# Attention of batches 0 and 1 ahead, with the recurrences, norms, keys and values of batches 2 and 3 done in pieces beside its units

## The chip, the cores and the metric

The kernel runs on one core of one Trainium2 chip. The metric is the device time of one execution in microseconds, the median over several runs. The core has five engines with an instruction queue each: PE (TensorE, matrix products and transposes), DVE (VectorE), ACT (ScalarE), POOL (GpSimd) and SP (SyncE, which here only issues DMAs). Each works through its queue in order, and semaphores tie them together.

## The reference, cut to what matters

There are four batches of 256 tokens with 256 channels. The first layer mixes each token with the result of a recurrence in both directions, then runs attention (16 query heads, 4 key and value heads, head size 128, causal, rotary) and a mixture of experts; a second layer follows that the change leaves alone.

```
ratio[b] = ((nf + nb - ekv + euk*v) / max(df + db - ek + euk, 1e-8)) * (0.8 + 0.2*tf[b])   # nf, nb, df, db: scans over 256 tokens
x0[b]    = ratio[b] * sigmoid(x[b])
h[b]     = rmsnorm(x0[b]) * ln_w
q, k, v  = h @ wq, h @ wk, h @ wv ;  q, k = rope(q), rope(k)
x1       = x0 + softmax(mask(q @ k.T / sqrt(128))) @ v @ wo
h2       = rmsnorm(x1) * ff_ln_w  -> router, experts, second layer
```

## The kernel before

The order on every engine is written out by hand. The kernel has these stages around the change.

**Front.** For each of the four batches in turn VectorE runs `mixing_ratio(b)`: eight scans of 256 elements (lines 1146 and 1148), two sums of 1,024 elements (1157, 1159), a clamp, a reciprocal of 512 elements (1162) and a product (1165). GpSimd and ScalarE prepare its inputs (`recurrence_inputs`, `exponentials_of_batch`). TensorE transposes the ratio (`ratio_transposes`), VectorE multiplies it by the sigmoid (`first_input`, giving x0), ScalarE takes squares, GpSimd the inverse root (`rstd`), ScalarE normalises into xn, and TensorE transposes that (`hidden_transposes`). ScalarE and VectorE split it into a high and a low half in float16 (`hidden_high`, `hidden_low`). Each matrix product later is three products of such halves (`split_products`, line 422). The weights are split in the same way (`split_high`, `low_lanes`).

**Keys and values.** When all four batches are there, TensorE does 12 dummy products (`keep_clock`), then eight rounds: a key head's projection for a pair of batches (512 columns), and the values of one tile of 128 tokens. A rotation costs a product with cosines on VectorE (`rope`), a swap of halves in two copies on ScalarE (`swap_halves`), a product with sines and a sum on GpSimd (`rope_sum`, `rotated`); for keys VectorE does the product with sines (`times_sin`).

**Attention.** A unit is one query head for one pair of batches; units 0 to 15 are batches 0 and 1, units 16 to 31 batches 2 and 3. Step u does the projection of unit u, the scores of unit u-2, the exponentials of unit u-3, the transposes of the probabilities of unit u-4, the weighted values of unit u-5 and the output product of unit u-6, so 32 units take 38 steps (LAG is 6). The scores bank `sc2` and the transposes bank `pt2` are single: the scores of a unit wait for the row maxima of the one before, its transposes for the low half (`pT_low`) of the one before. From step 6 on the projection also has one bank only, `pb[0]`, since `pb[1]` and `pw` gather the output product. In steps 0 to 3 the output weights are split by ScalarE and VectorE (`wo_high`, `wo_low`).

After the attention come the residual, the second norm, the router, the experts and the second layer.

## Time and profile before

| | us |
|---|---|
| median of 3 runs | 656.7 (656.42 to 658.42) |
| profiled execution, its time | 657.72 |
| profiled execution, its span | 655.9 |
| busy in the span: PE, DVE, ACT, POOL | 518.6, 512.0, 357.5, 260.7 |

A line of the instructions in order of time gives the start in us from the span's beginning, the duration of the group in us, the engine, the line of the kernel, the operation, what it writes and reads, the shape, and how many instructions were merged. In square brackets stands how long the engine was idle before it and which instruction released it. The duration of a product counts until its result is written, so that of two that follow each other the durations overlap; the distance of the starts is what a product costs TensorE. The granted clock is TensorE's, 1.00 being full.

### The profile page before, as it was taken

The numbers are of one execution on the slowest core, as the hardware profiler recorded it, in microseconds if no ns is written. First come the engines' busy times: TensorE is split into PE (matmuls) and PEld (weight loads), VectorE is DVE, ScalarE is ACT, GpSimd is POOL, SyncE is SP. The second block draws the span as 40 slices with busy tenths as digits, with TensorE's granted clock in tenths as the row PEclk, the third lists the DMA queues.
The fourth block names the chain that finished last, engine by engine and source line by source line (L and its number), as shares of the span: only waits on it lengthen the run. The fifth ranks groups of instructions, "written<-read, shape, count | busy, mean of one in ns | idle before, by whom it ended". The sixth has DMA issues, their size and how long they took to land.

```text
span 655.9 us, 9463 instructions
## 1 busy us (share of the span) xinstructions
PE 518.6 (79%) x3103; PEld 351.0 (54%) x3103; DVE 512.0 (78%) x973; ACT 357.5 (55%) x760; POOL 260.7 (40%) x212
## 2 busy tenths in 40 slices
PE   2011298689999999998389979999999999566775
PEld 1000133368888788887235656656655666433453
DVE  4999868688888888874609859888889689469993
ACT  3226235777777778774034363744563455437671
POOL 4465014754444445422381486460271320170011
PEclk9999999899999999999579998999999999968797
DMA  9200003050000000000931662081526010030000
GB/s 269 113 0 0 0 1 128 1 169 2 0 2 1 1 1 17 17 1 33 306 107 33 211 204 49 9 248 38 184 69 201 16 33 17 20 105 20 9 25 32
DMA packets 28363, 44.24 MB, mean 67 GB/s; under 512 B 4795, under 2 KB 21435, under 8 KB 28059
## 3 DMA queue, kind: packets, MB, share of 16 engines
q1 hardware_dynamic: 20843, 31.43, 14.5%
q0 software_dynamic: 3072, 8.14, 5.2%
q10 hardware_dynamic: 4400, 4.06, 1.8%
q8 instruction: 26, 0.43, 0.3%
q14 instruction: 22, 0.18, 0.1%
HBM read 38.51 MB, written 5.12 MB: 67 GB/s over the span
## 4 chain that ended last, share of the span: by engine, by line
PE 50%; DVE 30%; issue 6%; ACT 6%; POOL 4%; DMA 2%; DVEq 0%; SPq 0%; ACTq 0%; POOLq 0%; PEldq 0%
PE pw L422 9%; PE pb L422 8%; PE pb L611 8%; PE sc L463 5%; PE sc L611 5%; PE po L422 4%; PE pt L474 3%; DVE areg L1162 2%; DVE areg L1148 2%; DVE areg L1146 2%; PE pt L620 2%; POOL breg L1737 1%; DVE areg L1509 1%; DVE rs L1564 1%; DVE areg L1159 1%
## 5 line engine op out<-in xcount | busy, mean ns | idle before, releaser
L611 PE MATMUL pb<-wreg,areg 128*128 x184 | 85.3, 607 | 0.8 <-ACT areg L962 0.8
L1709 POOL TENSOR_TENSOR breg<-breg,con 128x512 f32<-128x512 f32 x32 | 40.7, 1272 | 80.2 <-ACT breg L861 80.2
L422 PE MATMUL pw<-areg 128*128 128x256 f16 x406 | 57.6, 276 | 10.1 <-DVE areg L1517 10.1
L611 PE MATMUL sc<-wreg,areg 128*128 x184 | 63.2, 486 | 0.0
L422 PE MATMUL pb<-areg,wreg 128*128 128x512 f16 x240 | 58.9, 382 | 2.0 <-ACT breg L861 1.9
L869 ACT ACTIVATE breg<-breg,mx 128x128 f32<-128x128 f32 (+1 forms) x128 | 56.5, 445 | 1.6 <-DVE mx L1270 1.6
L611 PEld LDWEIGHTS pb<-wreg,areg 128*128 128x128 f32 x184 | 34.2, 196 | 36.1 <-issue 35.5
L463 PE MATMUL sc<-areg,breg 128*128 128x128 f32 (+1 forms) x256 | 48.7, 334 | 5.5 <-DVE mx L1270 4.3
L422 PEld LDWEIGHTS pw<-areg 128*128 128x128 f16 x406 | 39.6, 99 | 19.9 <-DVE areg L1517 13.8
L1704 POOL TENSOR_TENSOR breg<-breg 128x512 f32<-128x512 f32 x32 | 44.5, 1390 | 4.5
L463 PEld LDWEIGHTS sc<-areg,breg 128*128 128x128 f32 x256 | 38.8, 194 | 13.2 <-POOL breg L1704 4.2
L1751 POOL DMA_INDIRECT areg<-h_dram,row_ids x23 | 31.4, 1366 | 35.3 <-PE po L603 22.5
L878 ACT CAST breg<-pt 128x768 f16<-128x768 f32 x32 | 25.6, 799 | 33.6 <-PE pt L474 33.6
L996 ACT ACTIVATE areg<-pb 128x512 f32<-128x512 f32 x23 | 13.8, 599 | 53.6 <-PE pb L611 53.5
L611 PEld LDWEIGHTS sc<-wreg,areg 128*128 128x128 f32 x184 | 33.2, 190 | 18.3
L399 PE MATMUL sc<-con,areg 128*128 128x128 f32 x16 | 4.5, 434 | 46.0 <-DVE areg L1165 46.0
L974 ACT ACTIVATE areg<-wreg 128x1792 f16 x23 | 39.6, 1723 | 0.4 <-issue 0.4
L1270 DVE CUSTOM_DVE_ANT_0 breg<-sc,con 128x128 f32<-128x128 f32 (+1 forms) x128 | 38.0, 353 | 2.1 <-issue 0.8
L1503 DVE TENSOR_TENSOR areg<-areg,pb 128x512 f32<-128x512 f32 x23 | 15.7, 683 | 30.6 <-ACT areg L996 21.4
L1219 DVE TENSOR_TENSOR breg<-pb,con 128x512 f32<-128x512 f32 x40 | 27.5, 687 | 14.4 <-PE pb L422 11.8
L422 PE MATMUL po<-breg,areg 128*128 128x256 f16 (+1 forms) x384 | 36.9, 246 | 0.3 <-DVE areg L1281 0.3
L422 PEld LDWEIGHTS pb<-areg,wreg 128*128 128x128 f16 x240 | 22.5, 99 | 27.2 <-ACT breg L861 3.4
(249 smaller groups left out, 1311.5 us busy)
## 6 DMA issues: line engine op xcount, KB each, us to landing
wreg<-in_L_ffn_w SPq DMA_DIRECT2D x24, 896.0 KB, 8.2
ys_dram<-areg ACTq DMA_DIRECT2D x23, 128.0 KB, 2.1
wreg<-in_L_ffn_wq SPq DMA_DIRECT2D x1, 2048.0 KB, 9.4
wreg<-in_L_ffn_wo SPq DMA_DIRECT2D x1, 2048.0 KB, 8.1
areg<-in_fside_BxSxS ACTq DMA_DIRECT2D x4, 256.0 KB, 5.2
x_in<-in_x SPq DMA_DIRECT2D x4, 256.0 KB, 4.2
h_dram<-areg SPq DMA_DIRECT2D x8, 128.0 KB, 1.7
out_dram<-areg SPq DMA_DIRECT2D x8, 128.0 KB, 1.7
```

The costliest lines, as they stand in the source:

```text
L422: last = nc.tensor.matmul(bank, w(a), m(b), start=first and k == 0, stop=final and k == 2)
L463: last = nc.tensor.matmul(sc2[:, b, o:o + w], qr[:, buf, b * S + qb * P:b * S + (qb + 1) * P], kT[:, kv, pair * PAIR + b * S:pair * PAIR + ...
L474: last = nc.tensor.transpose(pt2[:, b, k * P:(k + 1) * P], pr[:, buf, b, k * P:(k + 1) * P], ident)
L611: last = nc.tensor.matmul(bank, xsT[:, parity, c * P:(c + 1) * P], wreg[:, bass.ds(base + (m * C + c) * FF + lo, w)], start=c == 0, stop=c ...
L869: last = nc.scalar.activation(pr[:, parity, b, o:o + w], pr[:, parity, b, o:o + w], ACT.Exp, bias=mx[:, parity, k:k + 1], scale=-1.0, accu ...
L878: nc.scalar.copy(pT[:, parity, 0], pt2[:, :, 0:BLK]).then_inc(s["pThi_done"], 1)
L974: nc.scalar.activation(w2s[parity][0].rearrange("p c n -> p (c n)"), wreg[:, bass.ds((e % RING) * WEXP + 2 * C * FF, FC * D)], ACT.Copy, s ...
L1219: V.tensor_tensor(t1[:, parity, :].rearrange("p (b n) -> p b n", b=2), bank[:, :].rearrange("p (b n) -> p b n", b=2), rope_cos.rearrange(" ...
L1270: last = V.tensor_tensor_reduce(out=pr[:, parity, b, o:o + w], in0=sc2[:, b, o:o + w], in1=mask[:, o:o + w], scale=-SCALE, scalar=3e38, op ...
L1704: G.tensor_tensor(dst, t1[:, parity, :], t2[:, parity, :], ALU.add).then_inc(s["radd_done"], 1)
L1709: G.tensor_tensor(t2[:, parity, :].rearrange("p (b n) -> p b n", b=2), t2[:, parity, :].rearrange("p (b n) -> p b n", b=2), rope_sin.rearr ...
L1751: G.indirect_dma_start(out=xs[n % 4], out_offset=None, in_=h2_dram[:, :], in_offset=bass.IndirectOffsetOnAxis(ap=row_ids[:, n:n + 1], axis ...
```

## The change

The front on VectorE, TensorE and ScalarE now does batches 0 and 1 only; then four keys and four values of these, and the attention steps begin. `HEADS` lists what is projected in each of 36 steps: 32 query heads and, at steps 14, 16, 18 and 19, the keys of batches 2 and 3 with one tile of their values each. Units keep their lags from the step of their query, so there are 42 steps and holes in the pipeline behind the four key steps.

The recurrence of batch 2 is cut into eight pieces: four pairs of scans run in the four key rounds, the other four in steps 0 to 3. Batch 3's eight pieces run in steps 4 to 7, two a step. The splitting of the low halves of the query weights is cut into four groups of heads, one in front of the key rounds and three in steps 0 to 2, and the output weights move to steps 5, 8, 11 and 14. The transposes of ratio and hidden rows of batches 2 and 3 are done in halves in the unused quarter of the banks `sc2` and `pt2` (steps 4, 5, 8, 9 and 8, 9, 12, 13); squares, inverse roots and normalising are in steps 6, 7, 10 and 11. ScalarE splits all high halves of the weights before batch 0's squares, and takes batch 3's exponentials behind batch 1's high half. All products with sines are on GpSimd. The sigmoid is written over x, so x is loaded a second time during the attention; xn and the squares have a place of their own. Parts of the diff that say the same (semaphore names, the second of two like helpers) are left out.

```diff
 LAG = 6
+FIRST = 2
+HEADS = tuple([("q", u) for u in range(14)] + [("k", 4), ("q", 14), ("k", 5), ("q", 15), ("k", 6), ("k", 7)] + [("q", u) for u in range(16, QU)])
+STEP_OF = {u: t for t, (kind, u) in enumerate(HEADS) if kind == "q"}
+UNIT_AT = {t: u for u, t in STEP_OF.items()}
+STEPS = len(HEADS) + LAG
+TURN = STEP_OF[H - 1] + LAG + 1
+RATIO_AT = {4: (2, 0), 5: (2, 1), 8: (3, 0), 9: (3, 1)}
+HIDDEN_AT = {8: (2, 0), 9: (2, 1), 12: (3, 0), 13: (3, 1)}
+HIDDEN_UNIT = {part: UNIT_AT[at - 4] for at, part in HIDDEN_AT.items()}
+OUT_WEIGHTS_AT = {5: 0, 8: 1, 11: 2, 14: 3}
 SCALE = float(HD) ** -0.5
...
+        xn = cut(w_up, 0, 512)
+        square = cut(w_up, 512, TT * D).rearrange("p (i n) -> p i n", i=TT)
 
...
 
-            sp.wait_ge(s["qkvhi_done"], 1)
-            sp.wait_ge(s["qkvlo_done"], 2)
+            sp.wait_ge(s["qkvhi_done"], 2)
+            sp.wait_ge(s["qkvlo_done"], 5)
             sp.dma_start(stage_wo, t["L0_ffn_wo"].rearrange("(h p) n -> p h n", p=P)).then_inc(s["wo_in"], 16)
+
+            sp.wait_ge(s["x0_ready"], B)
+            for b in range(B):
+                sp.dma_start(x_in[:, b].rearrange("p (i d) -> p i d", i=TT), tokens(t["x"], b)).then_inc(s_x[b], 16)
 
...
+            def ratio_half(b, i):
+
+                pe.wait_ge(s["ratT_ready"], b + 1)
+                pe.wait_ge(s["x0_ready"], b)
+                if i == 1:
+                    pe.wait_ge(s["x0h_ready"], b - FIRST + 1)
+                for c in range(C):
+                    last = nc.tensor.transpose(sc2[:, c, BLK:BLK + P], cond_buf[0][4][:, c * S + i * P:c * S + (i + 1) * P], ident)
+                last.then_inc(s["rath_done" if i == 0 else "rat_done"], 1)
...
+            def head(at):
+
+                kind, n = head_at(at)
+                r = KVH + at
+                pe.wait_ge(s["swap_done"], r - 1 if r < KVH + LAG else r)
+                if at >= 1 and head_at(at - 1)[0] == "k":
+                    pe.wait_ge(s["vlo_done"], head_at(at - 1)[1] + 1)
+                if kind == "k":
+                    pe.wait_ge(s["hlo_done"], B)
+                    pe.wait_ge(s["hi_done"], B)
+                    proj(None, head_bank(r), H * HD + (n - KVH) * HD, 1)
+                else:
+                    if n < H and n % 4 == 0:
+                        pe.wait_ge(s["qkvlo_done"], 2 + n // 4)
+                    proj(None, head_bank(r), (n % H) * HD, n // H)
+
+            def step(at):
+                kind, n = head_at(at)
+                if kind:
+                    head(at)
+                if at == 1:
+                    pe.wait_ge(s["vlo_done"], KVH)
+                if at in (1, 2):
                     keep_clock(pw[:, :], 4)
-                if within(u, 2):
-                    scores(u - 2, parity)
-                if within(u, 4):
-                    prob_transposes(u - 4, parity)
-                if within(u, 5):
-                    weighted_values(u - 5, 1 - parity)
-                if within(u, 6):
-                    project_out(u - 6)
-
-            pe.wait_ge(s["zeros_ready"], 2)
-            pe.wait_ge(s["x0_ready"], B)
+                if at - 1 in RATIO_AT:
+                    b, i = RATIO_AT[at - 1]
+                    pe.wait_ge(s["x0h_ready" if i == 0 else "x0_ready"], b - FIRST + 1 if i == 0 else b + 1)
+                u = unit_at(at, 2)
+                if u is not None:
+                    scores(u, u % 2, RATIO_AT.get(at))
+                if at - 1 in HIDDEN_AT:
+                    b, i = HIDDEN_AT[at - 1]
+                    pe.wait_ge(s["hloh_done" if i == 0 else "hlo_done"], b - FIRST + 1 if i == 0 else b + 1)
+                u = unit_at(at, 4)
+                if u is not None:
+                    prob_transposes(u, u % 2, HIDDEN_AT.get(at))
+                u = unit_at(at, 5)
+                if u is not None:
+                    weighted_values(u, u % 2)
+                u = unit_at(at, 6)
+                if u is not None:
+                    project_out(u)
+                if kind == "k":
+                    pe.wait_ge(s["swap_done"], KVH + at + 1)
+                    value_products(n, pb[0])
+
             attention_steps(step)
 
...
+            split_high(H, H + KVH)
+            nc.scalar.activation(qkv16[:, 0, :, 20 * HD:], stage[:, :, 20 * HD:], ACT.Copy, scale=WS).then_inc(s["qkvhi_done"], 1)
+            split_high(0, H).then_inc(s["qkvhi_done"], 1)
             act.wait_ge(s["norm_in"], 48)
-            for b in range(B):
-                squares(b)
-                if b >= 1:
-                    hidden_high(b - 1)
-                normalise_rows(b)
-                if b + 2 < B:
-                    exponentials_of_batch(b + 2, b % 2, cond_buf[0])
-                if b == 1:
-                    split_high()
-            hidden_high(B - 1)
-
+            squares(0)
+            normalise_rows(0)
+            exponentials_of_batch(2, 0, cond_buf[0])
+            hidden_high(0)
+            squares(1)
+            normalise_rows(1)
+            hidden_high(1)
+            exponentials_of_batch(3, 1, cond_buf[0])
 
             HH = HD // 2
...
+            def step(at):
+                kind, n = head_at(at)
+                u = unit_at(at, 3)
+                if u is not None:
+                    exponentials(u, u % 2)
+                if at in HIDDEN_AT:
+                    hidden_high_half(*HIDDEN_AT[at])
+                u = unit_at(at, 4)
+                if u is not None:
+                    pT_high(u, u % 2)
+                if kind:
+                    swap_halves(KVH + at, head_bank(KVH + at), at % 2)
+                u = unit_at(at, 5)
+                if u is not None:
+                    o_high(u)
+                if at in OUT_WEIGHTS_AT:
+                    wo_high(OUT_WEIGHTS_AT[at])
+                if kind == "k":
+                    value_high(n, pb[0])
+                if at in (6, 10):
+                    squares((at - 6) // 4 + FIRST)
+                if at in (7, 11):
+                    normalise_rows((at - 7) // 4 + FIRST)
+                if TURN + 1 <= at < TURN + 5:
+                    squares_of_tile(at - TURN - 1)
 
             attention_steps(step)
...
+            def first_recurrence_pieces(b):
+                E2, U2, fwd, bwd, rat = cond_buf[0]
+
+                def scan_pair(c, k):
+                    a = decay[:, 0, c, b:b + 1].to_broadcast([P, S])
+                    cols = slice(c * S, (c + 1) * S)
+                    if (c, k) == (0, 0):
+                        dve.wait_ge(s["e_ready"], b + 1)
+                    src = E2[:, b % 2, k, cols]
...
+                def divide():
+                    link(invert(1))
+                    dve.wait_ge(s["rat_done"], b)
+                    V.scalar_tensor_tensor(rat, fwd[:, 0, :], tf[:, 5, b:b + 1], bwd[:, 1, :], ALU.mult, ALU.mult)\
+                        .then_inc(s["ratT_ready"], 1)
+
+                return [lambda: scan_pair(0, 0), lambda: scan_pair(0, 1), lambda: scan_pair(1, 0), lambda: scan_pair(1, 1),
+                        add, add_bonus, lambda: invert(0), divide]
+
+            mixing_ratio(0)
+            clamp_keys(2)
+            first_input(0)
+            mixing_ratio(1)
+            clamp_keys(3)
+            first_input(1)
+            hidden_low(0)
             dve.wait_ge(s["con_in"], 16)
 
...
+            def query_low(g):
+
+                if g == 0:
+                    dve.wait_ge(s["qkvhi_done"], 2)
+                for c in range(C):
+                    for q in range(2):
+                        last = low_lanes(c, q, 4 * g, 4 * g + 4)
+                last.then_inc(s["qkvlo_done"], 1)
+
+            query_low(0)
+            hidden_low(1)
 
...
+            for n in range(KVH + 1):
+                if n < KVH:
                     rope(n, pb[n % 2], n % 2)
...
-                    if n == 2 * C - 1:
-                        last.then_inc(s["qkvlo_done"], 1)
+                    v_low(n - 1, (po, pw)[(n - 1) % 2])
+
+            beside = {0: (lambda: query_low(1), p2[4]), 1: (lambda: query_low(2), p2[5]), 2: (lambda: query_low(3), p2[6]), 3: (p2[7],),
+                      4: (p3[0], p3[1]), 5: (p3[2], p3[3]), 6: (p3[4], p3[5]), 7: (p3[6], p3[7])}
 
...
+            def step(at):
+                kind, n = head_at(at)
+                if kind:
+                    rope(KVH + at, head_bank(KVH + at), at % 2)
+                if at == TURN:
                     residual(0, 0)
                     residual(0, 1)
-                if within(u, 3):
-                    normalise(u - 3, 1 - parity)
-                if within(u, 2):
-                    row_max(u - 2, parity)
-                if within(u, 4):
-                    pT_low(u - 4, parity)
-                if within(u, 5):
-                    o_low(u - 5)
-                if u < 4:
-                    wo_low(u)
-                if H + LAG + 3 <= u < H + LAG + 7:
-                    second_norm(u - H - LAG - 3)
+                u = unit_at(at, 3)
+                if u is not None:
+                    normalise(u, u % 2)
+                u = unit_at(at, 2)
+                if u is not None:
+                    row_max(u, u % 2)
+                if at in RATIO_AT:
+                    first_half(*RATIO_AT[at])
+                u = unit_at(at, 4)
+                if u is not None:
+                    pT_low(u, u % 2)
+                if at in HIDDEN_AT:
+                    hidden_low_half(*HIDDEN_AT[at])
+                u = unit_at(at, 5)
+                if u is not None:
+                    o_low(u)
+                if at in OUT_WEIGHTS_AT:
+                    wo_low(OUT_WEIGHTS_AT[at])
+                if kind == "k":
+                    v_low(n, pb[0])
+                for piece in beside.get(at, ()):
+                    piece()
+                if TURN + 3 <= at < TURN + 7:
+                    second_norm(at - TURN - 3)
 
             attention_steps(step)
...
-            for b in range(B):
-                if b + 1 < B:
-                    recurrence_inputs(0, b + 1)
+            recurrence_inputs(0, 1)
+
+            def first_rstd(b):
                 pool.wait_ge(s["ssq_ready"], b + 1)
                 rstd(TT * b, TT, s["rstd_ready"])
 
+            first_rstd(0)
+            recurrence_inputs(0, 2)
+            first_rstd(1)
+            recurrence_inputs(0, 3)
...
-            def rope_sum(n, parity):
+            def rope_sum(n, parity, dst, u=None):
 
                 pool.wait_ge(s["swap_done"], n + 1)
                 G.tensor_tensor(t2[:, parity, :].rearrange("p (b n) -> p b n", b=2), t2[:, parity, :].rearrange("p (b n) -> p b n", b=2),
                                 rope_sin.rearrange("p (a n) -> p a n", a=1).to_broadcast([P, 2, S]), ALU.mult).then_inc(s["sin_done"], 1)
-                if n >= KU + 2:
...
-                rotated(n, n % 2, kT[:, n % KVH, n // KVH * PAIR:(n // KVH + 1) * PAIR])
+            for n in range(KVH):
+                rope_sum(n, n % 2, keys_of(n))
```

## Rows read from the trace of the kernel before

**Rows 1.** Stages: us, busy (instructions) of PE PEld DVE ACT POOL, PEclk, DMA, GB/s

```profile
48.90:81.67 32.77, 5.37 (x20) 3.71 (x21) 29.74 (x39) 14.71 (x31) 10.83 (x11) 1.00 0.00 0
...
110.58:144.40 33.82, 26.36 (x148) 16.54 (x146) 26.71 (x72) 24.84 (x59) 21.58 (x15) 0.95 0.25 82
144.40:283.40 139.00, 138.85 (x1098) 112.95 (x1096) 117.44 (x356) 108.05 (x307) 65.59 (x54) 1.00 0.02 5
```

**Rows 2.** TensorE in order of time, one full step: start, duration, line, operands

```profile
205.56 1.46 PE L422 MATMUL pb<-areg,wreg 128*128 128x512 f16 x6
206.85 1.47 PE L463 MATMUL sc<-areg,breg 128*128 128x128 f32 x8
208.16 0.82 PE L474 MATMUL pt<-con,breg 128*128 128x128 f32 x6
208.82 1.15 PE L422 MATMUL po<-breg,areg 128*128 128x256 f16 x12
209.81 0.82 PE L422 MATMUL pb<-wreg,areg 128*128 128x256 f16 x6
...
211.12 1.46 PE L422 MATMUL pb<-areg,wreg 128*128 128x512 f16 x6
```

**Rows 3.** TensorE in order of time, hidden transposes, first products, first scores

```profile
52.16 1.11 PE L410 MATMUL pt<-con,areg 128*128 128x128 f32 x4 [5.19 <-ACT areg L829]
...
80.76 1.11 PE L410 MATMUL pt<-con,areg 128*128 128x128 f32 x4 [3.79 <-ACT areg L829]
...
86.79 1.49 PE L422 MATMUL pb<-areg,wreg 128*128 128x512 f16 x6
...
119.26 1.58 PE L463 MATMUL sc<-areg,breg 128*128 128x128 f32 x8 [1.22 <-POOL breg L1704]
...
124.17 2.70 PE L463 MATMUL sc<-areg,breg 128*128 128x128 f32 x8 [2.04 <-DVE mx L1270]
```

**Rows 4.** VectorE in order of time, a slow sum, key weights, a value's low half

```profile
22.89 3.26 DVE L1159 TENSOR_TENSOR areg<-areg 128x1024 f32<-128x1024 f32 x1
...
80.26 1.42 DVE L1203 SCALAR_TENSOR_TENSOR wreg<-wreg 128x256 f16<-128x256 f32 x4
...
92.11 0.68 DVE L1234 TENSOR_TENSOR areg<-po,areg 128x512 f16<-128x512 f32 x1
```

**Rows 5.** ScalarE in order of time, squares, batch 3's exponential, a swap copy

```profile
32.85 0.42 ACT L819 ACTIVATE breg<-x 128x256 f32<-128x256 f32 x1 [9.00 <-DVE x L1172]
...
52.02 0.61 ACT L778 ACTIVATE areg<-areg 128x512 f32<-128x512 f32 x1
...
89.04 0.58 ACT L860 COPY breg<-pb 64x512 f32<-64x512 f32 x1 [6.29 <-DVE breg L1219]
```

**Rows 6.** GpSimd in order of time, recurrence inputs and a rotated query

```profile
21.86 3.21 POOL L1692 TENSOR_TENSOR areg<-areg 128x1024 f32<-128x1024 f32 x1
...
59.06 2.37 POOL L1692 TENSOR_TENSOR areg<-areg 128x1024 f32<-128x1024 f32 x1
...
134.14 1.27 POOL L1709 TENSOR_TENSOR breg<-breg,con 128x512 f32<-128x512 f32 x1 [2.19 <-ACT breg L861]
135.56 1.27 POOL L1704 TENSOR_TENSOR breg<-breg 128x512 f32<-128x512 f32 x1
```

**Rows 7.** VectorE in order of time, the recurrence of batch 3

```profile
63.90 0.68 DVE L1146 TENSOR_TENSOR_SCAN areg<-decay,areg 128x256 f32<-128x256 f32 x1
...
68.69 1.22 DVE L1157 TENSOR_TENSOR areg<-areg 128x1024 f32<-128x1024 f32 x1
69.94 1.22 DVE L1159 TENSOR_TENSOR areg<-areg 128x1024 f32<-128x1024 f32 x1
...
71.66 3.35 DVE L1162 RECIPROCAL areg<-areg 128x512 f32<-128x512 f32 x1
75.05 0.75 DVE L1165 SCALAR_TENSOR_TENSOR areg<-areg,tf 128x512 f32<-128x512 f32 x1
```

**Rows 8.** A stretch of the ramp, with the columns of rows 1

```profile
124.00:126.00 2.00, 1.83 (x7) 1.68 (x8) 0.79 (x3) 1.98 (x7) 1.66 (x2) 0.60 0.00 0
```

More of the change, by code:

```diff
@@ L344, in attention_steps @@
         def attention_steps(step):
-            for u in range(QU + LAG):
-                step(u, u % 2)
+            for at in range(STEPS):
+                step(at)
         def side_pieces(ratio, weight, down):
@@ L471, in prob_transposes @@
                     pe.wait_ge(s["pTlo_done"], u)
+                if hidden:
+                    hidden_half(*hidden)
                 for b in range(2):
@@ L884, in o_high, with value_high @@
                 nc.scalar.copy(oT[:, u % 2, 0, :], po[:, :]).then_inc(s["ohi_done"], 1)
-            for n in range(KU):
+            def value_high(n, bank):
+                act.wait_ge(s["v_done"], n + 1)
+                nc.scalar.copy(v16[:, 0, n, :], bank[:, :]).then_inc(s["vhi_done"], 1)
+            for n in range(KVH):
                 swap_halves(n, pb[n % 2], n % 2)
-                act.wait_ge(s["v_done"], n + 1)
-                nc.scalar.copy(v16[:, 0, n, :], (po, pw)[n % 2][:, :]).then_inc(s["vhi_done"], 1)
+                value_high(n, (po, pw)[n % 2])
             def wo_high(u):
@@ new lines, in hidden_low_half @@
+            def hidden_low_half(b, i):
+                dve.wait_ge(s["hih_done" if i == 0 else "hi_done"], b - FIRST + 1 if i == 0 else b + 1)
+                cols = slice(b * S + i * P, b * S + (i + 1) * P)
+                for c in range(C):
+                    last = V.scalar_tensor_tensor(hT[:, 1, c, cols], pt2[:, c, BLK:BLK + P], wln[:, c:c + 1], hT[:, 0, c, cols],
+                                                  ALU.mult, ALU.subtract)
+                last.then_inc(s["hloh_done" if i == 0 else "hlo_done"], 1)
@@ L1710, in rope_sum, with keys_of @@
                                 rope_sin.rearrange("p (a n) -> p a n", a=1).to_broadcast([P, 2, S]), ALU.mult).then_inc(s["sin_done"], 1)
-                if n >= KU + 2:
-                    pool.wait_ge(s["score_done"], n - KU - 1)
-                rotated(n, parity, qr[:, parity, :])
+                if u is not None and u >= 2:
+                    pool.wait_ge(s["score_done"], u - 1)
+                rotated(n, parity, dst)
+            def keys_of(n):
+                return kT[:, n % KVH, n // KVH * PAIR:(n // KVH + 1) * PAIR]
             pool.wait_ge(s["con_in"], 16)
-            for n in range(KU):
-                rotated(n, n % 2, kT[:, n % KVH, n // KVH * PAIR:(n // KVH + 1) * PAIR])
+            for n in range(KVH):
+                rope_sum(n, n % 2, keys_of(n))
             def second_rstd(i):
@@ L1721, in second_rstd, with step @@
                 rstd(i, 2, s["rstd2_ready"])
-            def step(u, parity):
-                if within(u, 0):
-                    rope_sum(KU + u, parity)
-                if u in (H + LAG + 2, H + LAG + 4):
-                    second_rstd(u - H - LAG - 2)
+            def step(at):
+                kind, n = head_at(at)
+                if kind == "q":
+                    rope_sum(KVH + at, at % 2, qr[:, n % 2, :], n)
+                elif kind == "k":
+                    rope_sum(KVH + at, at % 2, keys_of(n))
+                if at in (6, 10):
+                    first_rstd((at - 6) // 4 + FIRST)
+                if at in (TURN + 2, TURN + 4):
+                    second_rstd(at - TURN - 2)
             attention_steps(step)
```

154 lines of the change are left out of this document (76 added, 78 removed).

## The prediction

> **What bounds the kernel now.** I read the busy time by stage first, then each engine's instructions in order of time. Until 81.67 us VectorE sets the pace: in the stage that holds the recurrences of batches 2 and 3 it is busy 29.74 of 32.77 us, TensorE only 5.37 [rows 1]. Then come the keys and values, a ramp of seven attention steps, and 25 full steps in 139.00 us, 5.56 us each, with TensorE busy for 138.85 of them [rows 1]. One full step on TensorE is a projection 1.29, scores 1.31, transposes 0.66, weighted values 0.99, output 1.31 (distances of the starts) [rows 2]; VectorE is busy 117.44 / 25 = 4.70 us of it, of which some is one instruction's end drawn over the next one's start; I take 4.5. So early on TensorE idles for VectorE, later VectorE has 1 us spare a step. The change trades one against the other, and the question is what the trade costs.
>
> **The change part by part.**
>
> *Earlier start.* The transposes of batch 3's hidden rows start at 80.76 and the first key product at 86.79, 6.03 us later: the pipeline of dummy products stands between [rows 3]. Now batch 1's transposes release them; they start at 52.16 [rows 3], so the first key product comes at 52.16 + 6.03 = 58.2. VectorE's work before it (low half of batch 0 0.9, keys 1.4 [rows 4], values 1.2, first query heads 1.4, low half of batch 1 0.9) starts at 48.9 and ends near 55, under the dummy products. ScalarE's split of all weights, moved ahead, is near 7 us (by a 256-column pass of 0.42 and a copy of 512 columns of 0.58) in front of batch 0's squares, where ScalarE waited 9.00 us for VectorE [rows 5]: costed at nothing. Had the weights landed 3 us later, that would come out as delay.
>
> *GpSimd is late next.* ScalarE's exponential of batch 3's keys started at 52.02 [rows 5]; now it stands behind the high half of batch 1, so at 52.16 + 1.11 + 0.8 (two passes of 256 columns) = 54.1, 2.1 us later. GpSimd's inputs of batch 3 ended at 59.06 + 2.37 = 61.4 [rows 6], now 63.5, and the sine products, moved from VectorE to GpSimd, are queued behind them. A round there is a product and a sum: 1.42 from start to start, then 1.27 and a semaphore, 2.8 us [rows 6]. Four keys and the first query: 63.5 + 5 x 2.8 = 77.5, when the first scores may start, against 119.26 [rows 3]. VectorE's scans of batch 2 (1.2 a round) have room in these rounds.
>
> *VectorE in steps 0 to 7.* Rotating query 0 needs the sum of key 2, 63.5 + 3 x 2.8 = 71.9; I take 72.1. The pieces, by batch 3's rows [rows 7]: eight scans 68.69 - 63.90 = 4.8, so a pair 1.2; the add 1.25; bonus and clamp 71.66 - 69.94 = 1.7; the inverse 3.35, halved 1.7; the ratio 0.75. A query_low is like the keys' four passes, 1.4 [rows 4]; a half of x0 0.4; wo_low 1.25. The attention part alone is 0.6, 0.6, 1.7, 2.9, 3.8 in steps 0 to 4 and 4.5 from 5 on. Steps:
> 0: 0.6 + 1.4 + 1.25 = 3.25; 1: 0.6 + 1.4 + 1.7 = 3.7; 2: 1.7 + 1.4 + 1.7 = 4.8; 3: 2.9 + 1.7 + 0.75 = 5.35; 4: 3.8 + 0.4 + 2.4 = 6.6; 5: 4.5 + 0.4 + 1.25 + 2.4 = 8.55; 6: 4.5 + 1.25 + 1.7 = 7.45; 7: 4.5 + 3.4 + 0.75 = 8.65.
> Sum 48.35. TensorE's part of a step is at most 5.56, so VectorE sets steps 3 to 7.
>
> *GpSimd against VectorE.* A pass of 1,024 elements took 1.22 us with GpSimd idle (69.94) and 3.26 beside GpSimd's 3.21 us one [rows 4, 6, 7], so a piece in which both inputs are in SBUF can cost between 0 and 2.0 more. From step 3 on GpSimd's two operations lie behind the rotation and the swap, about 2 to 4.6 us into the step, and the pieces come after 4.5: little meets. In steps 0 to 2 GpSimd is busy without a gap, with some four long passes beside it. I take 0.5 for each, 2.0. The Trainium skill ("SBUF — State Buffer", Who interferes with whom) calls the shared port pair an exclusive lock that makes the second one wait out the other's whole instruction; the 3.26 agrees, and applied to every piece it is a rival below.
>
> So step 7 ends on VectorE at 72.1 + 48.35 + 2.0 = 122.5.
>
> *Steps 8 to 13.* The ratio of batch 3 is ready only at the end of step 7, and the scores of step 8 are queued behind its transposes on TensorE. From there: ratio half 0.5, scores 1.31, hidden half 0.5, transposes 0.66, values 0.99, output 1.31 = 5.3; 0.3 for the swap; step 9 5.56 + 1.0; step 10 5.56: 17.7, to 140.2. Before, step 11 began at 144.4 + 4 x 5.56 = 166.6: 26.4 ahead. In step 11 ScalarE has its usual 4.5 (108.05 / 25 = 4.3 busy [rows 1], and semaphores) plus a quarter of the output weights (1,024 columns, about 1.1) and the normalising 0.9 (two passes of 256), so 6.5; steps 12 and 13 carry hidden halves, 6.1. 18.7 against 16.7: 24.4 ahead.
>
> *Keys and values 4 to 7.* On TensorE that now has no slack, 4 x (1.29 + 1.30) = 10.4: 14.0 ahead. They add a wait: the value products are last in a step and share the one bank with the next projection, which waits for ScalarE's copy (0.58 as in [rows 5]), VectorE's subtraction (0.68 [rows 4]) and three semaphores. 1.3 is the least; with ScalarE's wo_high and VectorE's wo_low in front, as in step 14, 1.1 + 1.25 more. I take 1.65, since only step 14 has those in front: 6.6. 7.4 ahead.
>
> *Thin steps.* The four key turns leave holes; step 20 has only 1.29 + 0.99 of products, yet the next projection needs this one's swap: 1.3 + 0.7 + 1.2 (two copies of 0.58 [rows 5]) + 0.2 = 3.4. That is 1.1 and in step 21 0.1. The idle 139.00 - 138.85 = 0.15 of the full steps, before the turn to pair 1, goes. 7.4 - 1.2 + 0.15 = 6.35.
>
> *At nothing:* the second load of x by SP (one MB; DMA is idle in the attention), expert 0's weights, now sent after step 14, still more than 100 us before use, and the tail, which is as before. If x came late only GpSimd's xsum far behind would wait.
>
> The sum on the profiled run: span 655.9 - 6.4 = 649.5, its own time 657.7 - 6.4 = 651.3 (it was 1.0 over the median). Against the median of 656.7: **650.3 us**, 647 to 653 for this case.
>
> **Rivals.**
> *The overlap works better* (645): no contention (+2.0), waits of 1.3 at the values (+1.4), step 11 not held by ScalarE (+0.9), thin steps free (+1.2): up to 5.5 more. For it: much of VectorE's spare 1 us is hidden in order; against: each of these terms has a row.
> *The clock falls* (656): at 124 us, after a 2.04 us gap, the granted clock was 0.60 [rows 8], between the levels 1.2 and 2.4 GHz, and scores took 2.70 instead of 1.58 [rows 3]; with the projection behind them, slow in the same way, I count 2.1 us a fall. In steps 5 to 7 TensorE has gaps of near 3.6 us (its last output ends 6.9 us into VectorE's 8.6, the next projection starts 1.9 into the next). I cost it at nothing because TensorE has 3 us of slack exactly there; if three falls show, 6.3 goes. The Trainium skill ("TensorE: Matmul & The Clock Gate", What's actually happening) says that throttled is the default state and activity releases it, which speaks against this change.
> *The value wait is long* (656.5): 1.65 + 1.7 in each of four steps, if ScalarE's copy and VectorE's subtraction come behind their step's other work every time. No gain is left.
> *The port* (662, the slower side): steps 0 to 7 hold 15 long two-input passes (8 scans, 4 adds, 2 ratios, 1 wo_low) and GpSimd 16 operations. If each pass loses 0.9, 13.5 instead of 2.0, the sum is -5.1. It decides from (6.4 + 2.0) / 15 = 0.56 each. For it 3.26 against 1.22; against it the order inside a step.
> That the change does nothing is excluded: each engine's order is written out.
>
> **How the numbers follow.** Forecast 0.45, better overlap 0.22, clock 0.11, value wait 0.10, port 0.12. A change within 0.3% (654.7 to 658.7) can't be told from none. Faster: 0.45 + 0.22 + 0.04 of the clock + 0.02 of the value wait = 0.73; same: 0.07 + 0.08 = 0.15; slower 0.12. The range leaves out the port and the best of the overlap: 644 to 657.
>
> **What would show it.** The first key product at 58.2, the first scores near 77.6, VectorE busy over 95% from 72 to 122, TensorE without a gap from step 9 on but for four gaps of about 1.65 behind the value products and one near step 20; the attention's end some 6.4 us earlier. It would be wrong if adds and scans in steps 0 to 7 take 2 us and more, if the granted clock is under 0.9 behind step 8, or if the value gaps are over 3 us.

## The result and the profile after

The changed kernel takes 673.0 us in the median of 8 runs (672.5 to 675.2) against 656.65 (655.6 to 658.8) for the kernel before: a ratio of 1.0249, with an interval of 1.0229 to 1.0269. The forecast was 650.3, faster. It is slower by 2.5%.

The stages first, in the columns of [rows 1]. The cuts lie at the first key product, at the end of the early keys and values, at the projection of step 10, and in front of the late keys, which the thin steps follow.

```profile
58.98:74.90 15.92, 12.97 (x53) 5.41 (x52) 13.26 (x14) 6.98 (x12) 13.69 (x9) 0.89 0.01 2
74.90:147.78 72.88, 49.26 (x288) 34.28 (x286) 66.32 (x145) 36.54 (x101) 29.81 (x22) 0.88 0.09 30
147.78:167.00 19.22, 18.71 (x143) 14.78 (x144) 17.80 (x52) 17.48 (x52) 10.00 (x10) 1.00 0.18 55
167.00:230.00 63.00, 52.23 (x371) 37.23 (x370) 39.02 (x100) 36.05 (x91) 25.69 (x21) 0.97 0.13 45
```

From 74.90 to 147.78 VectorE is busy for 66.32 of 72.88 us: it sets the pace for longer than it did in the front it was taken from. From 167 to 230 nothing is full, neither TensorE (52.23 of 63.00) nor VectorE (39.02): there the steps are set by waits. TensorE in order of time shows where; these are the lines that answer to [rows 3], then the ratio's transposes of step 4 and of step 8, and one key step.

```profile
53.05 1.12 PE L425 MATMUL pt<-con,w_up 128*128 128x128 f32 x4 [5.27 <-ACT w_up L901]
...
58.98 1.46 PE L457 MATMUL pb<-areg,wreg 128*128 128x512 f16 x6
...
81.18 1.58 PE L504 MATMUL sc<-areg,breg 128*128 128x128 f32 x8 [0.70 <-POOL breg L1871]
...
99.31 0.66 PE L440 MATMUL sc<-con,areg 128*128 128x128 f32 x2 [5.99 <-DVE areg L1328]
99.76 2.77 PE L504 MATMUL sc<-areg,breg 128*128 128x128 f32 x8
...
134.69 0.66 PE L440 MATMUL sc<-con,areg 128*128 128x128 f32 x2 [5.30 <-DVE areg L1328]
135.14 2.57 PE L504 MATMUL sc<-areg,breg 128*128 128x128 f32 x8
...
177.70 1.46 PE L457 MATMUL pb<-wreg,areg 128*128 128x512 f16 x6
182.12 2.72 PE L457 MATMUL pb<-areg,wreg 128*128 128x512 f16 x6 [2.96 <-DVE areg L1384]
```

The first scores are 38.1 us earlier than before (81.18 against 119.26), where the forecast had 41.7. What follows ate it. I follow the lead over the kernel before by its projections. Step 11 began at 166.6 before and begins at 153.35 now: 13.3 us ahead, where the forecast had 26.4. The last projection began at 278.58 before (step 31) and begins at 293.96 now (step 35): 15.4 us behind. What comes after it lasts 377.3 us before and 378.4 now, so -13.3 + 28.7 + 1.1 = 16.5 us, the difference of the two spans (655.9 and 672.4).

### The profile page after: what moved, and what is told of

Read it like the earlier page. It is cut to its first block, busy times and chain, and to the rows that moved or that the text cites. A ratio compares the mean times of both kernels' runs of the same rounds, so it can differ in the third digit from the quotient of the medians.

```text
span 672.4 us, 9520 instructions
## 1 busy us (share of the span) xinstructions
PE 524.2 (78%) x3103; PEld 353.0 (52%) x3103; DVE 518.4 (77%) x985; ACT 357.7 (53%) x768; POOL 271.4 (40%) x220
## 4 chain that ended last, share of the span: by engine, by line
PE 46%; DVE 31%; ACT 8%; issue 7%; POOL 4%; DMA 2%; SPq 0%; ACTq 0%; DVEq 0%; POOLq 0%; PEldq 0%
PE pb L457 8%; PE pb L683 8%; PE pw L457 8%; PE sc L504 5%; PE sc L683 5%; PE po L457 3%; PE pt L517 3%; PE pt L692 1%; POOL breg L1913 1%; DVE areg L1671 1%; DVE rs L1726 1%; DVE breg L1419 1%; DVE wreg L1352 1%; DVE areg L1308 1%; ACT breg L943 1%
## 5 line engine op out<-in xcount | busy, mean ns | idle before, releaser
L1876 POOL TENSOR_TENSOR breg<-breg,con 128x512 f32<-128x512 f32 x40 | 53.4, 1335 | 121.1 <-ACT breg L943 121.1
L457 PE MATMUL pb<-areg,wreg 128*128 128x512 f16 x240 | 61.6, 396 | 21.8 <-ACT breg L943 14.2
L504 PE MATMUL sc<-areg,breg 128*128 128x128 f32 (+1 forms) x256 | 52.1, 351 | 4.2 <-DVE mx L1419 3.5
L960 ACT CAST breg<-pt 128x768 f16<-128x768 f32 x32 | 25.5, 798 | 41.9 <-PE pt L517 41.9
L504 PEld LDWEIGHTS sc<-areg,breg 128*128 128x128 f32 x256 | 41.4, 208 | 11.4 <-POOL breg L1871 4.8
L1419 DVE CUSTOM_DVE_ANT_0 breg<-sc,con 128x128 f32<-128x128 f32 (+1 forms) x128 | 38.1, 353 | 9.0 <-PE pt L517 6.3
L1871 POOL TENSOR_TENSOR breg<-breg 128x512 f32<-128x512 f32 x32 | 41.4, 1293 | 4.5
L1378 DVE TENSOR_TENSOR breg<-pb,con 128x512 f32<-128x512 f32 x40 | 27.4, 685 | 20.3 <-PE pb L457 20.2
L942 ACT COPY breg<-pb 64x512 f32<-64x512 f32 x40 | 23.3, 583 | 30.7 <-DVE breg L1378 30.1
```

The source lines that it names most:

```text
L457: last = nc.tensor.matmul(bank, w(a), m(b), start=first and k == 0, stop=final and k == 2)
L504: last = nc.tensor.matmul(sc2[:, b, o:o + w], qr[:, buf, b * S + qb * P:b * S + (qb + 1) * P], kT[:, kv, pair * PAIR + b * S:pair * PAIR + ...
L942: nc.scalar.copy(t2[0:HH, parity, :], bank[HH:HD, :])
L960: nc.scalar.copy(pT[:, parity, 0], pt2[:, :, 0:BLK]).then_inc(s["pThi_done"], 1)
L1378: V.tensor_tensor(t1[:, parity, :].rearrange("p (b n) -> p b n", b=2), bank[:, :].rearrange("p (b n) -> p b n", b=2), rope_cos.rearrange(" ...
L1419: last = V.tensor_tensor_reduce(out=pr[:, parity, b, o:o + w], in0=sc2[:, b, o:o + w], in1=mask[:, o:o + w], scale=-SCALE, scalar=3e38, op ...
```

## The experiments

Each kernel ran beside the kernel before on the same chip. Since the start of the first key product moves by up to 2 us from one execution to another (57.0 to 59.0), I also compare the distance from it to the last projection: 235.0 us in the changed kernel. This distance comes from one profiled execution of each kernel, so it needs cutting into stages to show what an edit did. The table gives the stages in us, by the starts of VectorE's rotations (L1378 in the changed kernel) and of TensorE's projections; the remaining 44.48 us up to the last projection are the same in all.

| kernel | first key product to rotation of query 0 | to rotation of step 8 | to projection of step 11 | to step 14 | to step 20 | to step 27 |
|---|---|---|---|---|---|---|
| changed | 17.22 | 58.15 | 19.00 | 18.79 | 44.82 | 32.52 |
| e4 | 15.25 | 58.08 | 19.73 | 18.67 | 45.01 | 32.51 |
| e11 | 14.78 | 42.78 | 17.74 | 18.68 | 45.01 | 32.53 |
| e3 | 18.12 | 50.73 | 20.03 | 18.78 | 43.33 | 32.51 |
| e1 | 18.09 | 56.30 | 19.32 | 18.10 | 40.84 | 29.59 |
| e2 | 17.12 | 56.48 | 18.87 | 18.10 | 38.58 | 29.58 |
| e5 | 18.78 | 49.23 | 19.49 | 18.10 | 38.58 | 29.59 |
| e6 | 19.61 | 46.83 | 14.40 | 16.90 | 39.48 | 33.67 |
| e7 | 19.42 | 47.68 | 18.08 | 18.10 | 38.58 | 29.58 |

Behind step 11 kernels with the same order agree within 0.2 us, but for 1.5 us of lower clock in step 15 that e3 doesn't have, so differences there are the edits'. In front of it up to 1.3 us, and in step 8 up to 1.4 us (12.96 to 14.37), come and go where nothing was edited: in step 8 it is how long the lower clock lasts.

**e4: three pairs of scans left out of the key rounds.** The lines `p2[n]()` for n = 0, 1, 2 are taken out, so part of batch 2's recurrence isn't computed.

```diff
                     rope(n, pb[n % 2], n % 2)
-                    p2[n]()
+                    if n == 3:
+                        p2[n]()
```

> Leaves out three of batch 2's four pairs of scans, those in key rounds 0 to 2 (part of the recurrence isn't computed). Port theory: GpSimd's products and sums in the rounds go from 1.5 to 1.7 us back to 1.27, VectorE's last scans of 2.8 and 1.7 us are gone, and the first scores come at 77 to 78 us in place of 81.2. Rival (GpSimd's late start, behind batch 3's recurrence inputs, is all of it): first scores at 80.5 or later, products and sums still over 1.5.

It took 668.5 us, and the first scores came at 78.10, 3.1 us earlier; 0.8 of that is an earlier first key product. GpSimd in order of time with the VectorE scans beside it, first of the changed kernel, then GpSimd of this one (L1876 and L1877 are the products with sines, L1871 and L1872 the sums, L1308 a scan):

```profile
64.12 1.66 POOL L1876 TENSOR_TENSOR breg<-breg,con 128x512 f32<-128x512 f32 x1
65.86 1.52 POOL L1871 TENSOR_TENSOR areg<-breg 128x512 f32<-128x512 f32 x1
66.25 1.68 DVE L1308 TENSOR_TENSOR_SCAN areg<-decay,areg 128x256 f32<-128x256 f32 x1
67.34 1.65 POOL L1876 TENSOR_TENSOR breg<-breg,con 128x512 f32<-128x512 f32 x1
69.07 1.69 POOL L1871 TENSOR_TENSOR areg<-breg 128x512 f32<-128x512 f32 x1
69.63 1.68 DVE L1308 TENSOR_TENSOR_SCAN areg<-decay,areg 128x256 f32<-128x256 f32 x1
```

```profile
63.58 1.27 POOL L1877 TENSOR_TENSOR breg<-breg,con 128x512 f32<-128x512 f32 x1
64.93 1.26 POOL L1872 TENSOR_TENSOR areg<-breg 128x512 f32<-128x512 f32 x1
66.15 1.27 POOL L1877 TENSOR_TENSOR breg<-breg,con 128x512 f32<-128x512 f32 x1
67.50 1.27 POOL L1872 TENSOR_TENSOR areg<-breg 128x512 f32<-128x512 f32 x1
```

Without scans beside them the same operations are back at 1.27 us, and beside the one pair of scans that this run keeps they take 1.53 and 1.65. So the two engines do hold each other up, at 0.25 to 0.4 us for each GpSimd operation. VectorE loses more: both scans above end 0.55 us behind the end of the GpSimd operation beside them (67.93 against 67.38, 71.31 against 70.76), as if they had stood still until then. TensorE pays for it: the value's low half (`v_low`) stands behind the scans on VectorE, so the third value product waited 2.95 us for it (68.57), and the products behind ran at a lower clock (0.60 on average from 68.5 to 72.8). Without the scans that wait is gone. The port theory holds in the key rounds, at 2.2 us for the first scores. The Trainium skill ("SBUF — State Buffer", Who interferes with whom) says that a VectorE instruction with two inputs in SBUF contends with a GpSimd instruction that reads SBUF, under an exclusive lock; this run agrees.

**e11: the pieces left out.** The scans, the first sum and the reciprocals of batches 2 and 3 are gone (their ratio isn't computed); waits, the second sum and the last product stay.

> The changed kernel without the scans, the first sum and the reciprocals of batches 2 and 3 (work left out: their ratio is not computed). In steps 0 to 7 these lasted 18 us on VectorE. If VectorE's sum of work sets these steps, as the prediction's step said: the rotation of step 8 comes 15 us or more earlier, and the whole is near 657. Rival (the steps are set by what TensorE waits for, ratio, swap and the low clock, whatever VectorE has to do): 8 us or less.

It took 652.4 us. The rotation of step 8 starts at 114.70, against 134.35 in the changed kernel; 1.8 us of that is an earlier first key product, so the pieces cost 17.8 us up to there, 2.4 in the key rounds and 15.4 in steps 0 to 7. VectorE's work does set steps 0 to 7, and the rival falls. Of the 27.8 us by which the first key product is earlier than in the kernel before, the pieces take back 17.8.

**e3: the splitting of the query weights in front of the key rounds.**

```diff
             query_low(0)
             hidden_low(1)
+            for g in range(1, 4):
+                query_low(g)
...
-            beside = {0: (lambda: query_low(1), p2[4]), 1: (lambda: query_low(2), p2[5]), 2: (lambda: query_low(3), p2[6]), 3: (p2[7],),
+            beside = {0: (p2[4],), 1: (p2[5],), 2: (p2[6],), 3: (p2[7],),
```

> Only change against the changed kernel: query_low 1 to 3 stand on VectorE behind hidden_low(1), where it waits 4.5 us for the first key product, not in attention steps 0 to 2. There they took 3.21, 1.42 and 3.58 us. Port theory (the pieces of steps 0 to 2 cost VectorE what they last, and more beside GpSimd): the rotation of step 8 comes 5 to 8 us earlier and the time is 666. Rival (steps 0 to 3 are paced by GpSimd's sums and the ratio, not by VectorE's length): 0 to 2 us, 671 to 673.

667.3 us, ratio 1.0129 (1.0105 to 1.0154), and 228.0 us from first key product to last projection, 7.0 less. Steps 0 to 7 are 7.4 us shorter: the port theory holds. VectorE's lines of the changed kernel show what such a piece cost in steps 0 and 2, where four passes took 1.42 us in the front. In step 1, between 81.13 and 84.22, where GpSimd stood idle, they took 1.42 too. The last two lines are scans of step 4:

```profile
52.88 1.42 DVE L1352 SCALAR_TENSOR_TENSOR wreg<-wreg 128x256 f16<-128x256 f32 x4
...
76.80 3.21 DVE L1352 SCALAR_TENSOR_TENSOR wreg<-wreg 128x256 f16<-128x256 f32 x4
79.93 2.28 DVE L1314 TENSOR_TENSOR areg<-areg 128x1024 f32<-128x1024 f32 x1
...
88.56 3.58 DVE L1352 SCALAR_TENSOR_TENSOR wreg<-wreg 128x256 f16<-128x256 f32 x4
...
106.09 1.44 DVE L1307 TENSOR_TENSOR_SCAN areg<-decay,areg 128x256 f32<-128x256 f32 x1
107.45 1.69 DVE L1308 TENSOR_TENSOR_SCAN areg<-decay,areg 128x256 f32<-128x256 f32 x1
```

**e1: the swap ahead of the copy of the probabilities on ScalarE.**

```diff
                     exponentials(u, u % 2)
+                if kind:
+                    swap_halves(KVH + at, head_bank(KVH + at), at % 2)
                 if at in HIDDEN_AT:
                     hidden_high_half(*HIDDEN_AT[at])
                 u = unit_at(at, 4)
                 if u is not None:
                     pT_high(u, u % 2)
-                if kind:
-                    swap_halves(KVH + at, head_bank(KVH + at), at % 2)
```

> ScalarE does swap_halves ahead of hidden_high_half and pT_high in each attention step. Theory A (the swap is queued behind the copy of the probabilities, which waits for TensorE's transposes; so a step can't be shorter than projection + scores + transposes + 0.8 + 1.2): the waits of the projections for the swap shrink, 0.3 to 0.8 us in steps 9, 10, 13 and 14, 0.7 to 2 us in steps 21, 24, 25 and 26, together some 5 us; 668 us against the changed kernel's 673. Rival (these steps are held by VectorE's rotation or residual, not by ScalarE's order): under 1 us, 672 to 673.

662.5 us, ratio 1.0063 (1.0043 to 1.0082), and 226.7 us of distance, 8.3 less: more than either theory. Step 24 on ScalarE, of the changed kernel and of this one (L960 is the copy, L942 and L943 the swap):

```profile
235.90 0.80 ACT L960 CAST breg<-pt 128x768 f16<-128x768 f32 x1 [0.86 <-PE pt L517]
236.72 0.58 ACT L942 COPY breg<-pb 64x512 f32<-64x512 f32 x1
237.32 0.58 ACT L943 COPY breg<-pb 64x512 f32<-64x512 f32 x1
```

```profile
226.97 0.58 ACT L942 COPY breg<-pb 64x512 f32<-64x512 f32 x1
227.56 0.58 ACT L943 COPY breg<-pb 64x512 f32<-64x512 f32 x1
228.16 0.80 ACT L960 CAST breg<-pt 128x768 f16<-128x768 f32 x1
```

The projections of steps 24 and 25 are 5.5 us apart in the first (232.44, 237.95), 3.8 in the second (224.37, 228.19). Steps 20 to 26 are 2.9 us shorter, steps 11 to 13 by 0.7. The surplus over the expected 5 us has two sources. One is in steps 14 and 15, 1.5 us each: with the swap done earlier, ScalarE and VectorE are in time with the output weights, the wait behind the value products is 1.66 us (175.62 to 177.28) in place of 3.1, and the projection behind it no longer takes 2.72 us. This second half need not be the edit's: in e3 the wait is as long as in the changed kernel (2.96 us) and the projection takes 1.46. The other is in step 4: with the swap earlier, GpSimd's product with sines starts at 99.51 in place of 105.71 and is over when VectorE's four scans begin, which then take 2.3 us in place of 4.1:

```profile
104.88 0.68 DVE L1307 TENSOR_TENSOR_SCAN areg<-decay,areg 128x256 f32<-128x256 f32 x1
105.47 0.67 DVE L1308 TENSOR_TENSOR_SCAN areg<-decay,areg 128x256 f32<-128x256 f32 x1
```

**e2: e1, and the value products ahead of the output products,** so that these cover the copy and the subtraction.

> As the run before, and in the key steps the value products stand ahead of the output products, which then cover the copy and the subtraction. If the waits behind the value products (3.1, 1.65, 1.6, 1.7 us in the changed kernel, and the low clock after the first) are wholly this chain: 6 to 8 us less than the run before, 661. Rival (VectorE is late in these steps anyway, with wo_low and the low half of the output in front of v_low): 2 us less, 666.

662.3 us, ratio 1.0057 (1.0038 to 1.0076), which by time is e1's; the distance is 223.2 us, 3.5 less. Of this 2.3 us lie in steps 14 to 19, where the edit is; the rest lies in front of step 11, where nothing was edited. The waits behind the value products are gone or 0.3 us at most but for the first (1.13), but in two of the key steps a wait for the swap, 0.34 and 1.0 us, now stands in front of them. The effect is near the rival's 2 us and far from the theory's 6 to 8: the value products were waited for, but covering them does not win the whole wait.

**e5: e2 and e3 together.**

> The edits of e2 and e3 together: swap first, value products ahead of the output products, query_low 1 to 3 in front of the key rounds. The two parts lie in different steps (0 to 2, and 9 and later), so the theory expects the gains to add: e2 took 11 us off, e3 5.7, so 656, level with the kernel before. If both gains come from one and the same slack: 660 or more.

655.6 us, ratio 0.9965 (0.994 to 0.999), distance 218.2. From 235.0, e2's 11.8 and e3's 7.0 would give 216.2: the gains add but for 2 us, of which 1.5 is the lower clock of step 15, counted in both. This version is already a little faster than the kernel before.

**e6: e5, with ratio and hidden halves one step later.**

```diff
-HEADS = tuple([("q", u) for u in range(14)] + [("k", 4), ("q", 14), ("k", 5), ("q", 15), ("k", 6), ("k", 7)] + [("q", u) for u in range(16, QU)])
+HEADS = tuple([("q", u) for u in range(15)] + [("k", 4), ("q", 15), ("k", 5), ("k", 6), ("k", 7)] + [("q", u) for u in range(16, QU)])
...
-RATIO_AT = {4: (2, 0), 5: (2, 1), 8: (3, 0), 9: (3, 1)}
-HIDDEN_AT = {8: (2, 0), 9: (2, 1), 12: (3, 0), 13: (3, 1)}
+RATIO_AT = {5: (2, 0), 6: (2, 1), 9: (3, 0), 10: (3, 1)}
+HIDDEN_AT = {9: (2, 0), 10: (2, 1), 13: (3, 0), 14: (3, 1)}
```

> e5 with the halves of ratio and hidden rows one step later (5, 6, 9, 10 and 9, 10, 13, 14), squares and normalising too, and the first of the late keys at step 15 in place of 14. Theory: in the changed kernel the scores of steps 4 and 8 stand on TensorE behind the ratio's transposes, which wait for the last piece of VectorE's step before (6.0 and 5.3 us idle, then a low clock and 3 us of idle VectorE); a step later the ratio is long there, so 3 to 5 us less than e5. Rival (VectorE's sum of work sets these steps whatever TensorE waits for): under 1 us.

652.3 us, ratio 0.9911 (0.9883 to 0.9939), distance 215.4, 2.8 less than e5. That small sum hides a large gain and a large loss. Steps 0 to 7 are 2.4 us shorter, the stretch from there to step 11 5.1 and steps 11 to 13 1.2: the wait of 5.3 us in step 8 is gone, and the theory holds. But steps 20 to 26 are 4.1 us longer, nearly all of it in step 24, which lasts 8.2 us for e5's 3.8. The late keys stand in a new order, and the normalising of a unit's probabilities (L1407) now meets GpSimd's product with sines:

```profile
210.04 1.27 POOL L1878 TENSOR_TENSOR breg<-breg,con 128x512 f32<-128x512 f32 x1 [1.54 <-ACT breg L943]
210.07 3.19 DVE L1407 TENSOR_TENSOR breg<-breg,sums 128x256 f32<-128x256 f32 x2
214.51 2.90 PE L504 MATMUL sc<-areg,breg 128*128 128x128 f32 x8 [3.02 <-DVE mx L1421]
```

In e5 the same two products on VectorE take 1.02 us: they start 0.34 us ahead of GpSimd's there (220.21 and 220.55), and it is GpSimd's that takes 1.81. In e6 they start 0.03 us behind it and take 3.19, the row maxima behind them are late, and TensorE's next scores wait 3.02 us and then run at a granted clock of 0.50. No run tried to take this back.

**e7: e5, with ten dummy products in each of steps 3, 4 and 5.**

> e5 with ten dummy products of 512 columns in each of steps 3, 4 and 5, in front of the scores. Clock theory: TensorE's clock does not fall in the gap before the first ratio transposes, scores(2) goes from 2.8 to 1.5 us and the transposes from 1.0 to 0.8, and the time is 1.5 to 2.5 us under e5. Rival: the low clock is hidden behind VectorE's pieces, within 0.5 us of e5, or the dummies themselves hold the scores up by 1 to 2 us.

654.1 us, ratio 0.994 (0.9917 to 0.9963), distance 215.9, 2.3 less than e5. In the changed kernel the granted clock was 0.50, the lower level of 1.2 GHz, from 99.30 to 102.00, after 6 us without a product:

```profile
96.00:99.30 3.30, 0.00 (x0) 0.02 (x1) 3.27 (x9) 1.86 (x8) 2.16 (x2) 0.56 1.08 363
99.30:102.00 2.70, 2.69 (x10) 2.43 (x11) 1.47 (x4) 0.00 (x0) 0.00 (x0) 0.50 0.08 23
```

With the dummies the scores behind the ratio take 1.48 us:

```profile
90.01 2.32 PE L408 MATMUL pw<-zeros 128*128 128x512 f16 x10
92.98 0.41 PE L440 MATMUL sc<-con,areg 128*128 128x128 f32 x2 [0.64 <-DVE areg L1330]
93.23 1.48 PE L504 MATMUL sc<-areg,breg 128*128 128x128 f32 x8
```

Steps 0 to 7, where the dummies are, are 1.55 us shorter, at the low end of what the theory expected; the other 1.4 us that it gains behind them come in step 8, which has no dummies and differs as much between kernels that were not edited there. The interval of the times overlaps e5's. So the clock theory holds by the trace of one execution, at about 1.5 us, and the times alone don't show it.

**e8: the kernel before with e1's edit.**

> The kernel before, with ScalarE's swap ahead of pT_high in each step. Its steps 7 to 31 are full (TensorE has 1.31 + 0.99 us of output and value products behind the transposes, which cover the copy and most of the swap), so the theory expects under 1.5 us, from the ramp alone: 656 to 657.5. If the queue order mattered in full steps too: 4 us or more.

655.5 us, ratio 0.9979 (0.9957 to 1.0), distance 192.0 against 191.8: at most a slight gain. In these full steps the order doesn't matter.

**e9, e10, e12: combinations.** e9 is e6 with e7's dummies and `v_low` ahead of the scan pieces in the key rounds; e10 is e9 with `exponential_of_keys(3)` ahead of `hidden_high(1)`; e12 is e10 with the scan pieces ahead of `v_low` again.

> e6 (swap first, value products ahead of the output, query_low early, ratio and hidden halves a step later), with e7's dummy products, and v_low ahead of the scan pieces in the key rounds. v_low is what TensorE waited for 3.9 us with the third value products, which then ran at the low clock. If these waits lie on the path: 3 us under e6's 652.3. Rival (GpSimd's sums pace the rounds anyway, and the dummies gain nothing where the ratio is no longer waited for): within 1 us of e6.

> e9 with ScalarE's exponential of batch 3's keys ahead of hidden_high(1), as in the kernel before, into the 1.2 us in which it waits for the transposes. My term 'GpSimd is late next' says that GpSimd's inputs of batch 3 and all sums behind them then start 2.1 us earlier and the first scores too: 1.5 to 2 us under e9. Rival (the sums in the rounds are held by VectorE's scans and by the rotations, not by their start): under 0.5 us.

> e6 with e7's dummy products and e10's early exponential, but with the scan pieces ahead of v_low again. If the scan pieces' place does not matter (e9's rival) this lands with e6 and e10, 0.991 to 0.995 of the kernel before; if ranking v_low first cost e9 and e10 something, because the scans then meet GpSimd's products, it is the fastest, under 0.991.

Their ratios are 0.9947 (0.9929 to 0.9964), 0.9946 (0.9924 to 0.9968) and 0.9939 (0.9918 to 0.996), each a little above e6's; the distances are 215.7, 215.1 and 216.2, e6's being 215.4. None is told apart from e6 by its distance, and the rivals of e9 and e12 hold; e10 is 0.6 us of distance and 1.7 us of median under e9, with ratios that are equal, so its gain isn't shown. All three carry e6's long step 24 (8.0 to 8.5 us). In e10 GpSimd's inputs of batch 3 do start at 53.20 in place of 55.34, but its first product with sines waits 2.90 us and starts at 65.05, not earlier than e9's 64.21: behind an earlier start stood the next wait.

## Why the prediction was wrong

The front and the first key product were near (58.2 forecast, 58.98). Then the terms, each as the forecast put it:

| step of the prediction | forecast | measured |
|---|---|---|
| rotation of query 0 | 72.1 | 76.20 |
| from there to the rotation of step 8 | 50.35 | 58.15 |
| from there to the projection of step 11 | 17.7 | 19.0 |
| steps 11 to 13 | 18.7 | 18.8 |
| waits at the four values | 6.6 | 8.1 behind them and 0.9 before the last, and 1.5 of low clock behind the first |
| thin steps | 1.2 | 5.9 |

**"VectorE's scans of batch 2 have room in these rounds."** This failed. They had room on VectorE and none beside GpSimd: its 1.27 us became up to 1.69, one scan took 2.77 us, and TensorE waited 2.95 us for the low half of a value behind them. Of the 4.1 us by which query 0 is rotated late, 0.8 is the start, 2.4 are the scans (e11 has none: 14.78 for 17.22), and 0.9 is there without any scan and stays open. e4 shows the same with three pairs left out: 2.0 us.

**"I take 0.5 for each, 2.0."** This was the largest mis-sized term. By the starts, the two query splits of steps 0 and 2 took 3.1 and 3.5 us for 1.4, the add 2.3 for 1.25, bonus and clamp 2.65 for 1.7, the four scans of step 4 4.1 for 2.4: 7.6 us more, not 2.0. With the 2.97 us that VectorE stands idle in step 4 that is 10.6 us, against the 9.8 by which these steps exceed their summed work of 48.35. I had counted "four long passes" and left out that a query_low is four short ones, each of which can be held up by itself; e3 takes 7.4 us off these steps for pieces that the forecast priced at 4.2. In bonus and clamp it was the clamp that was long (1.37 us for 0.43), beside a GpSimd product. The forecast's "from step 3 on little meets" was wrong in step 4, nearly right in steps 5 to 7, where the scans took 0.67 to 0.68 and the add 1.42 for 1.22. It was wrong in step 4 because of the swap: e1, which moves only that, has these scans at 2.3 us.

So the port was real, but not as its rival had it. Of the rival's 15 passes, the scans of step 4 and the two adds lost 3.0 us together, 0.2 each, far from the 0.56 from which it decides; 3.8 us were lost by the two query_lows and 0.95 by the clamp, which it did not list. Alone, 7.6 in place of 2.0 would have left a gain of 0.8.

**The scores behind the ratio.** I had seen this in step 8 and not in step 4, where VectorE then stands idle for 2.97 us in front of its row maxima, for scores that run at the low clock for 2.77. "I cost it at nothing because TensorE has 3 us of slack exactly there" failed in these two places: the slack was eaten by the wait in front. e6 takes 2.4 us off steps 0 to 7 and 5.1 off the stretch behind, e7 about 1.5 off. So the rival of the clock was real as well: the scores of steps 4, 6 and 8 took 2.77, 2.93 and 2.57 us for 1.48, and the projection of step 15 2.72 for 1.46.

**"The next projection needs this one's swap: 3.4."** The chain was wrong, not only its size. On ScalarE the swap stood behind `pT_high`, which waits for TensorE's transposes. A step with scores and transposes therefore lasts at least projection 1.29 + scores 1.31 + transposes 0.66 + copy 0.8 + swap 1.16 and the semaphores, about 5.5 us (steps 24 and 25 lasted 5.51 and 5.52), however little else is in it. In a full step of 5.56 that is hidden, so the full steps of before show no wait at this place; in the thin steps nothing hides it. Steps 21, 24 and 25 paid for it (2.9 us shorter together in e1), and so did steps 9 and 12, which hold halves (1.2). e1 shows it, and e8 that in full steps it doesn't matter. The chain that the forecast did name, projection to swap, cost about 1 us in step 20 and stays in every version.

**What was right:** that no step beyond 8 lies on VectorE's sum of work; the products of the late keys; the tail, within 1.1 us. Of the signs of being wrong two came, the add of 2.28 us and the first value gap of 3.1; the granted clock behind step 8 did not fall under 0.9 (1.00 and 0.97). VectorE was busy for 91% from 72 to 122, not over 95%. One sum was off: the rival of the value wait adds up to 650.3 + 4 x 1.7 = 657.1, not 656.5; it did not come in that size (2.0 us a value, not 3.35). **The forecast's sign** failed by addition: a sum of 6.4 us from terms of 26 gained and 20 given back stands no error of 13 and 9 us. The trade itself, as the experiments leave it, is worth having, if barely: with its faults of order mended it is 0.9% faster than the kernel before in e6 and 0.5 to 0.6% in e9, e10 and e12, against 0.2% for e1's edit in the kernel before.

That the low clock behind the first late value was on the path, e3 shows: there the wait is as long (step 14 lasts 9.97 us, 9.98 in the changed kernel), the clock doesn't fall, and step 15 lasts 5.56 us in place of 7.03. Left open is what the long step 24 of e6 hides: about 4 us, if the meeting with GpSimd could be avoided (an estimate from 8.2 against 3.8 us).

## What to carry to other kernels

When work moves beside a pipelined loop, read each queue of the loop in order for an instruction that waits for a later stage than those behind it; full steps hide such an order and thinned ones show it. Work that moves next to an engine that holds it up is priced beside that engine from the start, instruction by instruction. A wait ahead of TensorE's next product can cost it the clock as well as the wait: 5.99 and 5.30 us of idle did so here, while behind the same 3.13 us the scores took 1.55 us in e1, 2.15 in the changed kernel and 2.90 in e4. And a small total can be two large terms: compare stage by stage, as with e6, before an edit is called small.

## What was not expected of the hardware

Four short passes on VectorE suffered more beside GpSimd (3.21 and 3.58 us for 1.42) than one long one of 1,024 elements did (2.28 for 1.22). GpSimd's operations of 1.27 us lengthened by a regular 0.25 to 0.4 us beside scans, though by 1.0 (2.31 us at 84.22) beside a sum of 1,024 elements that VectorE had begun 0.03 us earlier. In e6 a start 0.03 us behind GpSimd's made two VectorE products of 1.03 us last 3.19, and with the wait and the clock behind them a whole step 4.4 us longer.
